# An mLSTM stage rebuilt: transposed running maximum, scores per head in four banks, another order of steps

**Profile.** One profiled execution on the slowest core, in us unless ns is written; L12 is line 12 of the kernel. 1 busy time (PEld: TensorE's weight loads), 2 busy tenths in 40 slices (PEclk: granted clock), 3 DMA queues, 4 the chain that ended last, 5 costly groups with the idle time before them and its releaser, 6 DMA issues.

```text
span 943.6 us, 22113 instructions
## 1 busy us (share of the span) xinstructions
PE 823.7 (87%) x8288; PEld 617.2 (65%) x8288; DVE 725.7 (77%) x1592; ACT 490.7 (52%) x1156; POOL 569.1 (60%) x430
## 2 busy tenths in 40 slices
PE   4788966878875789999999879999999999995997
PEld 1344434656644567777787767877787878874885
DVE  4588784576756878888888749869888888884795
ACT  3435321445734566666666544456666666662542
POOL 4277653577454657777777624547777777763341
PEclk9899985676767799999999979999999999997999
DMA  9000000010200000000000000000000000000011
GB/s 290 1 1 0 1 12 0 27 42 24 83 1 0 2 2 1 3 1 3 2 2 2 2 2 1 1 1 2 2 2 2 2 3 1 2 3 1 23 35 34
DMA packets 15160, 14.62 MB, mean 15 GB/s; under 512 B 1024, under 2 KB 12416, under 8 KB 15056
## 3 DMA queue, kind: packets, MB, share of 16 engines
q1 hardware_dynamic: 14384, 12.34, 4.2%
q10 hardware_dynamic: 672, 0.88, 0.3%
HBM read 11.12 MB, written 2.10 MB: 14 GB/s over the span
## 4 chain that ended last, share of the span: by engine, by line
PE 66%; DVE 14%; POOL 7%; issue 6%; ACT 6%; DMA 0%; DVEq 0%; POOLq 0%; ACTq 0%
PE ps_R L960 6%; PE ps_R L971 6%; PE ps_Q L943 5%; PE ps_Q L945 4%; PE ps_Q L944 4%; PE ps_Q L991 4%; PE ps_R L1019 4%; PE ps_R L1286 4%; PE ps_T L232 3%; PE ps_T L1004 2%; PE ps_S L1004 2%; PE ps_O L982 2%; POOL a_acc L467 2%; DVE a_prod L365 2%; PE ps_R L562 2%
## 5 line engine op out<-in xcount | busy, mean ns | idle before, releaser
L1194 POOL TENSOR_TENSOR c_rot<-c_rsum,c_inv 128x1024 f32<-128x1024 f32 x64 | 121.8, 1903 | 118.3 <-ACT c_inv L1087 111.7
L1186 POOL TENSOR_TENSOR c_rsum<-c_rcos,c_rsin 128x512 f32<-128x512 f32 x128 | 160.5, 1274 | 36.1 <-DVE c_rsin L1115 35.8
L1114 DVE TENSOR_TENSOR c_rcos<-ps_Q,c_costab 128x512 f32<-128x512 f32 x128 | 87.8, 686 | 15.7 <-ACT c_sq L1039 14.6
L943 PE MATMUL ps_Q<-wqkv_hi,c_x_hi 128*128 128x512 f32 x192 | 84.2, 438 | 5.6 <-DVE c_x_lo L1135 5.3
L1115 DVE TENSOR_TENSOR c_rsin<-ps_Q,c_sintab 128x512 f32<-128x512 f32 x128 | 87.0, 680 | 0.0
L1101 DVE TENSOR_REDUCE c_ssum<-c_prob 128x8 f32<-128x512 f32 x64 | 43.8, 685 | 51.4 <-ACT c_prob L1079 51.4
L945 PE MATMUL ps_Q<-wqkv_hi,c_x_lo 128*128 128x512 f32 x192 | 77.5, 404 | 0.0
L1050 ACT ACTIVATE c_x_hi<-ps_O 128x128 fp32r<-128x128 f32 x64 | 17.7, 277 | 114.6 <-PE ps_O L983 114.6
L1143 DVE TENSOR_REDUCE c_ss<-c_sq 128x16 f32<-128x1024 f32 x64 | 77.3, 1207 | 0.0
L971 PE MATMUL ps_R<-lwo,c_oT 128*128 128x128 f32 x512 | 75.8, 292 | 1.6 <-ACT c_oT L1071 1.6
L944 PE MATMUL ps_Q<-wqkv_lo,c_x_hi 128*128 128x512 f32 x192 | 77.0, 401 | 0.0
(11 more groups left out here) (217 smaller groups left out, 2257.4 us busy)
## 6 DMA issues: line engine op xcount, KB each, us to landing
b_ctxT<-in_ctxT SPq DMA_DIRECT2D x8, 256.0 KB, 3.2
b_ctx<-in_ctx SPq DMA_DIRECT2D x8, 256.0 KB, 2.9
out<-Y SPq DMA_DIRECT2D x8, 256.0 KB, 2.3
wqkv<-in_wqkv SPq DMA_DIRECT2D x2, 768.0 KB, 8.4
w<-in_w SPq DMA_DIRECT2D x2, 341.0 KB, 5.7
X<-in_x SPq DMA_DIRECT2D x2, 256.0 KB, 4.5
X<-in_x SPq DMA_DIRECT2D x1, 512.0 KB, 8.4
lwo<-in_lwo SPq DMA_DIRECT2D x2, 256.0 KB, 6.4
```

The lines of the kernel that those rows point to most:

```text
L943: pe.matmul(out, x_hi[:, g % 2, :], w_hi[:, cols], start=True, stop=False)
L1114: dve.tensor_tensor(rcos[:, heads], qk[:, heads], costab[:, heads], ALU.mult).then_inc(s_rcos, 1)
L1186: pool.tensor_tensor(rsum[:, heads], rcos[:, heads], rsin[:, heads], ALU.add).then_inc(s_rsum, 1)
L1194: pool.tensor_tensor(rot[:], rsum[:], inv[:].unsqueeze(2).broadcast_to([P, 2 * LH, LHD]), ALU.mult).then_inc(s_rot, 1)
```

**Starting point.**

- time, median of 3: 947.89 us
- time of the profiled execution / its span: 945.39 us / 943.6 us
- busy: TensorE, VectorE, ScalarE, GpSimd: 823.7, 725.7, 490.7, 569.1 us
- mLSTM scans, first and last start: 167.6 and 269.7 us
- TensorE busy in 180 to 220, 220 to 260, 260 to 300 us: 32.27, 32.60, 26.56 us
- granted TensorE clock in the same: 0.71, 0.76, 0.69
- granted TensorE clock in 420 to 660 us: 0.97

**Computes.**

```python
def _mlstm_head(q, k, v, ig, fg, eps=1e-06):
    s, dh = q.shape
    log_f = jax.nn.log_sigmoid(fg)
    cs = jnp.concatenate([jnp.zeros((1, 1), log_f.dtype), jnp.cumsum(log_f, axis=0)], axis=0)
    neg = jnp.asarray(-0.7 * jnp.finfo(cs.dtype).max, cs.dtype)
    log_d = jnp.where(jnp.tri(s, dtype=bool), (cs - cs.T)[1:, 1:] + ig.T, neg)
    m = jnp.max(log_d, axis=-1, keepdims=True)
    d = jnp.exp(log_d - m)
    c = q @ (k.T / jnp.sqrt(dh)) * d
    n = jnp.maximum(jnp.sum(c, axis=-1, keepdims=True), jnp.exp(-m))
    return c / (n + eps) @ v
...
h = (h * jax.lax.rsqrt(var + 1e-06)).astype(h.dtype) * (1.0 + rms_scale)
...
x = x + xattn(_layernorm(x), ctx, ctx, ...)
```

**Modification.** The scan now runs over a tile of 64 partitions (two sequences side by side) and 64 times; its input comes straight from two small products per sequence with the gates instead of a transposition. The result stays transposed: for each of the 16 head and tile pairs one float32 product with a constant `pick` matrix, 64 rows by 128 columns, spreads it into the decay logarithm's bank, after the key mask. The GpSimd spreads, the rounding to two parts and the copies that turned the maximum back are gone; its negative comes from two small products. The scores are 32 products with 32 rows, one per tile, head and sequence, in four banks, with the plain transposed queries and context; the block-diagonal copy and the copy of the context's transpose are gone. The context is loaded directly into its padded tile, in three buffers. The gate bias enters as a product. The normalised input and both norms' shifts move from VectorE to ScalarE and GpSimd. The lags are 0 to 3 instead of 0 to 5, and the calls in `run` follow another order. Later stages use two single banks the other way round.

```diff
+    NB = 3
+    ctxpad = sb("ctxpad", [P, NB, GT, MH, MHD + 1])
...
-    ps_turn, ps_small, ps_score = ps["Q"][:, 0, :], ps["Q"][:, 2, :], ps["R"]
-    ps_gate = ps["Q"][:, 1, :].rearrange("p (j x) -> p j x", x=P)
-    ps_decay = (ps["T"], ps["S"])
+    banks = t["banks"]
+    ps_turn, ps_small = ps["T"], ps["Q"][:, 0, :]
+    ps_gate = ps["T"][:, 0:GT * 2 * MH].rearrange("p (j x) -> p j x", x=2 * MH)
+    ps_decay = (ps["Q"][:, 1, :], ps["Q"][:, 2, :])
+    ps_score = (banks[:, 5:7, 0:2 * P], banks[:, 4::3, 0:2 * P])
+    ps_out = ps["R"]
...
+                rows_in = dram["ctx"].rearrange("(t p) (h d) -> p t h d", p=P, d=MHD)
+                for j in range(GT):
+                    sp.dma_start(ctxpad[:, g % NB, j, :, 0:MHD],
+                                 rows_in[:, g * GT + j, :, :]).then_inc(s_ctx[g % NB], 16)
...
+        def gates(g):
+            pe.wait_ge(s_qT, g + 1)
+            pe.wait_ge(s_ctxT[g % NB], loaded(g))
+            pe.matmul(ps_gate, c("ident"), t["gate_bias"].unsqueeze(1).broadcast_to([P, GT, 2 * MH]),
+                      start=True, stop=False, skip_group_check=True)
+            for j in range(GT):
+                at = slice(j * P, (j + 1) * P)
+                pe.matmul(ps_gate[:, j, :], qT[:, g % 2, at], t["gate_q"], start=False, stop=False,
+                          skip_group_check=True)
+                mm = pe.matmul(ps_gate[:, j, :], ctxT[:, g % NB, at], t["gate_kv"][:], start=False, stop=True,
+                               skip_group_check=True)
+            mm.then_inc(s_gate, 1)
+        def sums(g):
+            pe.wait_ge(s_logf, g + 1)
+            if g == 0:
+                pe.wait_ge(w["q"], N)
+            wait(pe, s_floor, g)
+            pe.matmul(ps_small[:, C0:C0 + 2 * GH].rearrange("p (n x) -> p n x", n=2), c("tri"),
+                      logf[:, 0:GH].unsqueeze(1).broadcast_to([P, 2, GH]), start=True, stop=True,
+                      skip_group_check=True)
+            for s in range(2):
+                out = ps_small[heads(s), U0:U0 + SEQ]
+                pe.matmul(out, igate[rows(s), :], c("ident")[rows(s), rows(s)], start=False, stop=False,
+                          skip_group_check=True)
+                mm = pe.matmul(out, logf[rows(s), :], c("tri")[rows(s), rows(s)], start=False, stop=True,
+                               skip_group_check=True)
+            mm.then_inc(s_uT, 1)
+        def negm(g):
+            pe.wait_ge(s_u, g + 1)
+            pe.wait_ge(s_scan, g + 1)
+            for s in range(2):
+                mm = pe.matmul(ps_small[rows(s), M0:M0 + GH], umaxT[heads(s), :], pick[heads(s), :, s * SEQ],
+                               start=False, stop=True, skip_group_check=True)
+            mm.then_inc(s_neg, 1)
+        def decay_logs(g, b):
+            pe.wait_ge(s_scan, g + 1)
+            if g == 0:
+                pe.wait_ge(w["v"], N)
+                pe.wait_ge(w["k"], N)
+                pe.wait_ge(s_pick, 16)
+            wait(pe, s_dlog, 2 * g + b - 1)
+            pe.matmul(ps_decay[b], t["ident16"][:], t["keyquery16"][:], start=True, stop=False,
+                      skip_group_check=True)
+            for n in range(8):
+                mm = pe.matmul(ps_decay[b][:, n * SEQ:(n + 1) * SEQ], pick[:, 8 * b + n, :], umaxT[:],
+                               start=False, stop=True, skip_group_check=True)
+            mm.then_inc(s_mbc, 1)
+        def scores(g):
+            if g == 0:
+                pe.wait_ge(w["masked"], N)
+                pe.wait_ge(w["pv"], WIN * N)
+                pe.wait_ge(w["res"], N)
+            wait(pe, s_weight, 2 * g)
+            wait(pe, s_ho, g)
+            for j in range(GT):
+                        at = slice(j * P + s * SEQ, j * P + (s + 1) * SEQ)
+                        mm = pe.matmul(ps_score[hd // 2][rows(s), hd % 2, j * SEQ:(j + 1) * SEQ],
+                                       ctxT[heads(hd), g % NB, at], qT[heads(hd), g % 2, at],
+                                       start=True, stop=True, skip_group_check=True)
+            mm.then_inc(s_st, 1)
+        def output(g):
+            pe.wait_ge(s_weight, 2 * (g + 1))
+            pe.wait_ge(s_ctx[g % NB], GT * loaded(g))
...
+                        mm = pe.matmul(ps_out[rows(s), hd // 2, at:at + MHD + 1],
+                                       weight[rows(s), hd * GT + j, :], ctxpad[rows(s), g % NB, j, hd, :],
+                                       start=True, stop=True)
+            mm.then_inc(s_av, 1)
...
+            if live(i, 1, N):
+                sums(i - 1)
+                decay_logs(i - 1, 0)
+                negm(i - 1)
+                decay_logs(i - 1, 1)
+            if live(i, 0, N):
+                turn(i)
+            if live(i, 1, N):
+                scores(i - 1)
+            if live(i, 0, N):
+                gates(i)
+            if live(i, 1, N):
+                output(i - 1)
...
+        def running_max(g):
+            dve.wait_ge(s_uT, g + 1)
+            wait(dve, s_mbc, 2 * g)
+            wait(dve, s_neg, g)
+            dve.tensor_tensor_scan(umaxT[:], c("seqstart")[0:2 * MHD, 0:SEQ], ps_small[0:2 * MHD, U0:U0 + SEQ], 0.0,
+                                   ALU.add, ALU.max).then_inc(s_scan, 1)
...
+                input_stats(i)
+            if live(i, 1, N):
+                input_gate(i - 1)
+                log_forget(i - 1)
+            if live(i, 2, N):
+                outputs(i - 2)
+            if live(i, 1, N):
+                running_max(i - 1)
+                key_part(i - 1)
+            if live(i, 3, N):
+                output_stats(i - 3)
+            if live(i, 1, N):
+                decay_log_of(i - 1, 0)
+            if live(i, 2, N):
+                mean_squares(i - 2)
+            if live(i, 1, N):
+                decay_log_of(i - 1, 1)
+            if live(i, 2, N):
+                normed(i - 2)
+            if live(i, 1, N):
+                weights(i - 1, 0)
+                weights(i - 1, 1)
...
+        def scaled_mean(nrm, negated, out, g, s_negated, done):
+            pool.wait_ge(nrm.s_meanvar, (g + 1) * GT)
+            pool.tensor_scalar(negated[:], nrm.meanvar[:, :, 0], -1.0, None, ALU.mult).then_inc(s_negated, 1)
+            pool.wait_ge(nrm.s_rstd, g + 1)
+            pool.wait_ge(s_negated, g + 1)
+            pool.tensor_tensor(out[:], negated[:], nrm.rstd[:], ALU.mult).then_inc(done, 1)
...
 
-    for i in range(8):
+    for i in range(10):
         window(i)
-    for i in range(2):
-        window(8 + i)
-        mlstm(i)
+    mlstm(0)
     window(10)
     window(11)
-    for i in range(2, 8):
+    for i in range(1, 9):
         mlstm(i)
-    mlstm(8)
     causal(0, 0)
     mlstm(9)
     causal(0, 1)
     mlstm(10)
-    causal(0, 2)
-    causal(0, 3)
-    mlstm(11)
-    causal(0, 4)
-    causal(0, 5)
-    mlstm(12)
     for layer in range(DEPTH):
-        for i in range(6 if layer == 0 else 3, 32):
+        for i in range(2 if layer == 0 else 3, 32):
             causal(layer, i)
         for i in range(3):
             causal(layer, 32 + i)
...
+def pick_heads():
+    out = np.zeros((2, MHD, GT * MH, 2, SEQ), np.float32)
+    for s in range(2):
+        out[s, :GT * MH, :, s, :] = -np.eye(GT * MH)[:, :, None]
+    return out.reshape(2 * MHD, GT * MH, P)
```

More of the change, by code:

```diff
@@ L512, in mlstm @@
     weight = sb("b_weight", [P, GH, SEQ])
[L513 to L516, removed]
+    norm, inv = sb("b_norm", [P, GH]), sb("b_inv", [P, GH])
+    ho, hsq, hr, hn = (sb(f"b_{n}", [P, GH, MHD]) for n in ("ho", "hsq", "hr", "hn"))
+    negmean, ynegmean, shift, yshift = (sb(f"b_{n}", [P, GT]) for n in ("negmean", "ynegmean", "shift", "yshift"))
@@ new lines, in mlstm @@
+    ps_decay = (ps["Q"][:, 1, :], ps["Q"][:, 2, :])
+    ps_score = (banks[:, 5:7, 0:2 * P], banks[:, 4::3, 0:2 * P])
+    ps_out = ps["R"]
+    C0, M0, U0 = 0, GH, 128
+    s_pick, s_negmean, s_ynegmean = sem("b_pick_loaded"), sem("b_mean_negated"), sem("b_ymean_negated")
+    s_ctx = [sem(f"b_ctx_loaded{n}") for n in range(NB)]
+    s_ctxT = [sem(f"b_ctxT_loaded{n}") for n in range(NB)]
+    s_shift, s_h, s_turned, s_qT = (sem(f"b_{n}") for n in ("shift_ready", "h_ready", "turned", "qT_ready"))
@@ new lines, in mlstm @@
+    s_gate, s_igate, s_fabs, s_fexp, s_fln, s_logf = (
+        sem(f"b_{n}") for n in ("gates_done", "igate_ready", "fabs", "fexp", "fln", "logf"))
+    s_uT, s_u, s_scan, s_neg, s_floor, s_feps = (
+        sem(f"b_{n}") for n in ("uT_done", "u_ready", "scan_done", "negm_done", "floor_ready", "floor_eps_ready"))
+    s_mbc, s_dlog, s_decay, s_st, s_weight, s_av = (
+        sem(f"b_{n}") for n in ("decay_log_done", "decay_log_ready", "decay_ready", "scores_done", "weights_ready",
+                                "output_done"))
@@ L541, in sync, with rows, heads, loaded @@
+    s_norm, s_inv, s_ho, s_hsq, s_ms, s_lms, s_rms, s_hr, s_hn, s_x, s_yshift, s_y = (
+        sem(f"b_{n}") for n in ("norm", "inverse", "ho", "ho_squared", "meansquare", "log_ms", "rms", "hr_ready",
```

(187 more changed lines are left out.)

319 lines of the change are left out of this document (53 added, 266 removed).

**Predicted.** TensorE was taken to bound the eight mLSTM groups. At 14.3 us per group, 2 us less over all eight, plus about 6 us back at the end, the sum was -8 us: 940 us, range 924 to 962.

**Outcome.** The kernel now needs 2.7% more time.

The kernel after takes 973.12 us (median of four runs, 971.71 to 977.15), the kernel before beside it 948.13 us: ratio 1.027, 95% interval 1.024 to 1.031. It is slower by about 25 us. The profiled execution took 974.25 us, with a span of 972.2 us.

The account below looks back on a forecast made before the run.

Parts of the forecast that it names:

- stated way to be slower: Eight mLSTM groups: clock stays near 0.75, 17.5 us per group, 23 us more, less 6 at the end; 965 us; slower 0.33.
- The step that failed: the clock: TensorE in the mLSTM groups: less idle time ahead of the gates lifts the clock to near 0.9, 14.3 us per group.
- The amount of work: TensorE work per mLSTM group: 12.2 us at the high clock, 20 us at the low one.
- the decay logs at 7.7 us: Sixteen float32 products per group with the mask: 4 us at the high clock, 7.7 us at the low, 2.9 before.
- the scores at 2.3 us: Scores of each group as 64 passes of 64x64 at 0.036 us each: 2.3 us, against 2.26 us before.
- the two sums, 12.2 and 20 us: Estimated TensorE work per mLSTM group at the high clock and at the low clock.
- The wait behind the scan: TensorE in each group: 1.2 us idle while the scan waits behind the output arithmetic.
- The work taken from other engines: GpSimd spreads, ScalarE copies and small VectorE steps leave each group; they cost time only where TensorE waits for them.
- The end of the stage: End of the mLSTM stage, under the causal stage: two fewer pipeline steps give back about 6 us.

**Why the prediction was wrong.**

The prediction was 940 us (924 to 962) with 0.61 for faster; the kernel takes 973 us. Its stated way to be slower, 965 us, had the right kind and still too small a size.

**The cause.** The change replaced a few wide products over the whole height of TensorE's array by sixteen short products per group, with 64 rows, 64 streamed columns and 128-column weights. They cost 8.6 us per group, mask and negated maximum included, where the wide form cost 2.9 us. With the wide products of the decay logs and of the scores went the work behind which the clock had risen once in each group. The granted clock was 0.50 from 140 to 320 us; in the kernel before it averaged 0.69 to 0.76 from 180 to 300 us. A group takes 20.0 us instead of 14.6 us; over seven steps that is 37.8 us, of which about 10 come back at the end of the stage.

Per group the difference is made up of four parts: the decay logs +5.7 us (8.6 instead of 2.9), the scores -1.0 us (1.3 instead of 2.3), all other products of TensorE +3.2 us (9.7 instead of 6.5, at the lower clock and with the new bias and sums among them), and idle time -2.6 us (0.4 instead of 3.0). The 2.9 us of the wide form were themselves measured at a clock of 0.50, so +5.7 us is what the form costs with no help from the clock.

Without the sixteen products, and so without the running maximum in the decay logs, the kernel took 919.14 us; with them put back in a wide form of 64 rows, at the same low clock, 954.91 us. That the clock is part of the loss is shown by two kernels with ten useless 512-column products in one piece per group, alike but for the height of these ten: with 128 rows the clock averaged 0.67 and the kernel took 964.44 us, less than the 973.12 us without the ten; with 64 rows the clock stayed at 0.50 and it took 1010.59 us (one run each).

**The step that failed: the clock.** The prediction expected that the long idle stretch ahead of the gates would shrink and the clock therefore rise from 0.76 to near 0.9, which gave it 14.3 us per group. The idle time did shrink, from 3.0 to 0.4 us per group, and the clock fell to 0.50 and a group took 20.0 us. The trace of before said otherwise, had it been read in steps of a microsecond: the clock was 1.0 through the idle stretch (239 to 242 us) and fell during the gate and output products with TensorE fully busy. A mean clock beside a busy share had been taken for cause and effect. In the kernel after, TensorE is busy 39.2 of 40 us at 0.50.

The Trainium skill says in "TensorE: Matmul & The Clock Gate", section "Part 1: The HAM clock gate", that the default is the throttled state and that activity releases it. If activity is read as the busy share of the profile, the trace does not agree: TensorE was busy 98% of the time from 180 to 300 us and was granted 0.50, and the ten useless products raised the clock with 128 rows and did not with 64. The measurement decides.

**The amount of work: right, in part by luck.** The forecast for the low clock was 20 us of TensorE work per group; 19.6 us were measured. The prediction does not add the 20 us up. Of the terms that it names, the decay logs at 7.7 us were too small (8.3 us without the negated maximum), and the scores at 2.3 us, priced at the high clock, too large (1.3 us even at the low one); the two errors go opposite ways. Nor does it say how the two sums, 12.2 and 20 us, were mixed. Sharing the time between them gives 14.4 us per group at a clock of 0.9 and 16.4 us at 0.75; sharing the work gives 15.0 and 17.3 us. Its 14.3 fits the first way and its 17.5 the second.

**The wait behind the scan: oversized.** 1.2 us of idle time was forecast, while the scan waits for VectorE's output arithmetic; 0.39 us is left. VectorE does that arithmetic from 227.49 to 228.68 us, and TensorE spends nearly all of it on the new sums, from 227.37 to 228.58 us.

**The work taken from other engines: right in kind.** The prediction said that this work costs time only where TensorE waits for it. Busy VectorE fell from 29.3 to 16.0 us in the stretch from 220 to 260 us, GpSimd from 21.7 to 12.1. TensorE's idle time fell by 2.6 us per group with it; that was a real gain, and it was used up by 8.0 us more of TensorE work.

**The end of the stage: right in direction.** 6 us were forecast from the two pipeline steps fewer; about 10 of the 38.8 us by which the last scan is late come back.

**The size of the slower case.** It kept the clock at 0.75, the mean of before. But in the kernel before the clock rose only behind products that the change removes, so the case to price was 0.50: 20 us per group, 43 us for eight, less the same 6 us, gives 985 us by this estimate, and with the 10 us that came back 981 us.

Left open: how much of the 25 us is work and how much clock, as they multiply. In the kernel with ten 128-row products the same sixteen passes of a half took 2.00 us at the high clock and 3.67 us at the low one; the two kernels that differ in height are 6.1 us per group apart, for a longer group. Open too is which of the removed products raised the clock before, those of the decay logs or those of the scores (both with 128 rows): no run took out one alone. And the length of a piece was not varied alone either: nine such products per group in three short pieces left the clock at 0.50 in seven groups of eight, but it did rise in the eighth.

**What to carry to other kernels.**

Before trading wide products for many small ones, look at the granted clock in steps of a microsecond and find behind which products it rises; if the change removes those, price everything after at the low clock. Price a small float32 product by its weight load: sixteen passes with 128-column weights took 3.67 us here at the low clock with 64 rows and 64 streamed columns, and 3.49 us with 128 rows and 8 streamed columns. Work taken from engines that do not bound the stretch is worth only the idle time that it ends on the one that does: here 2.6 us per group, beside 8.0 us of added work.

**What the runs showed of the hardware.**

- TensorE was busy 98% of the time from 180 to 300 us (117.5 of 120 us) and was granted 0.50 throughout.
- Ten bf16 products of 512 columns in one piece raised the clock with 128 rows, in each of eight groups, and did not with 64 rows in any, although each streams as many columns in the same time (nine took 4.04 us with 64 rows, and four 1.89 us with 128, at the low clock).
- Once up, the clock held for some 7 us in the kernel before (237.4 to 244.2 us), through a microsecond in which TensorE was busy 0.27 of the time, and fell under full load. In the kernel with the ten 128-row products it held for about 10 us and about 3.4 us by turns.
- The load of a 64-row weight is not cheaper than that of 128 rows: 0.23 us per pass (3.67/16) for 64 rows, 0.22 us for the gates' 128 rows (sixteen passes from 240.29 to 243.78 us), both with 128 columns at the low clock; the load itself takes 328 and 333 ns. The Trainium skill states in "TensorE: Matmul & The Clock Gate", section "LDWEIGHTS (loading the stationary operand)", that a 32x128 weight load takes as long as a 128x128 one; the trace agrees, with 64 rows against 128.
- Score products of 32 rows and 64 columns, dealt over four row strips, took 1.28 us for 64 passes, 0.020 us each at the low clock; the forecast had priced them at 0.036 us by the causal stage's 64-row passes (74.2 us for 2048), most of them at the high clock.
